# One score round instead of two in the attention steps of 9 to 12 key tiles

**Trace summary.** One profiled execution on the slowest core, in us unless ns is written; L12 is line 12 of the kernel. 1 busy time (PEld: TensorE's weight loads), 2 busy tenths in 40 slices (PEclk: granted clock), 3 DMA queues, 4 the chain that ended last, 5 costly groups with the idle time before them and its releaser, 6 DMA issues. The chain is left out here.

```text
span 2925.9 us, 67422 instructions
## 1 busy us (share of the span) xinstructions
PE 2712.4 (93%) x22514; PEld 2216.9 (76%) x22514; DVE 1687.0 (58%) x4625; ACT 1412.2 (48%) x2637; POOL 786.8 (27%) x817
## 2 busy tenths in 40 slices
PE   5999499999999999999999999999699899899898
PEld 4888377777777787777777777777678888788787
DVE  6888376566576567567567567667341531532522
ACT  2000256666666656666666666566243243243342
POOL 3666513423422432431440441341300000000000
PEclk9999799999999999999999999999899899899899
DMA  4776412112112202202202211211344444445344
GB/s 145 231 226 199 156 38 82 66 39 81 66 39 81 77 28 81 78 28 88 71 29 85 71 59 57 81 65 39 139 152 147 161 144 152 151 144 192 114 146 153
DMA packets 147990, 305.90 MB, mean 105 GB/s; under 512 B 20660, under 2 KB 63412, under 8 KB 141112
## 3 DMA queue, kind: packets, MB, share of 16 engines
q1 hardware_dynamic: 129592, 267.09, 26.5%
q10 hardware_dynamic: 18048, 34.25, 3.8%
HBM read 201.64 MB, written 99.61 MB: 103 GB/s over the span
## 5 line engine op out<-in xcount | busy, mean ns | idle before, releaser
L642 ACT ACTIVATE rows<-rows,row_min 128x256 f32<-128x256 f32 (+14 forms) x480 | 600.1, 1254 | 24.9 <-issue 17.7
L650 ACT ACTIVATE pt<-ps_t 128x512 f32<-128x512 f32 (+3 forms) x800 | 401.8, 536 | 408.7 <-PE ps_t L796 406.9
L796 PE MATMUL ps_t<-ident,rows 128*128 128x128 f32 x4320 | 575.9, 281 | 3.8
L816 PE MATMUL ps_v<-pt,v 128*64 128x128 f32 x8704 | 564.8, 278 | 8.8 <-DVE pt L712 8.6
L816 PEld LDWEIGHTS ps_v<-pt,v 128*64 128x64 f32 x8704 | 470.4, 137 | 115.5 <-issue 79.7
L796 PEld LDWEIGHTS ps_t<-ident,rows 128*128 128x128 f32 x4320 | 468.3, 141 | 89.7 <-issue 70.8
L698 DVE CUSTOM_DVE_ANT_0 rows<-ps_s,bias,row_min 128x512 f32<-128x512 f32 (+3 forms) x768 | 463.4, 648 | 72.4 <-PE ps_s L774 72.4
L712 DVE COPY pt<-ps_t 128x512 f32<-128x512 f32 (+2 forms) x480 | 280.2, 600 | 288.0 <-PE ps_t L796 282.4
L698 DVE CUSTOM_DVE_ANT_0 rows<-ps_s,bias 128x512 f32<-128x512 f32 (+2 forms) x482 | 300.2, 661 | 188.9 <-PE ps_s L774 188.8
L774 PE MATMUL ps_s<-k_hi,q_hi 64*128 64x512 f32 (+2 forms) x1284 | 283.1, 437 | 83.4 <-POOL k_lo L602 56.3
L774 PEld LDWEIGHTS ps_s<-k_hi,q_hi 64*128 64x128 f32 x1284 | 123.7, 188 | 156.0 <-issue 87.5
(11 more groups left out here) (111 smaller groups left out, 4080.5 us busy)
## 6 DMA issues: line engine op xcount, KB each, us to landing
slab_hi<-slab_scratch SPq DMA_DIRECT2D x100, 512.0 KB, 3.7
slab_lo<-slab_scratch SPq DMA_DIRECT2D x100, 512.0 KB, 4.5
qk_scratch<-turned_qk SPq DMA_DIRECT2D x272, 64.0 KB, 2.3
qk_scratch<-turned_qk ACTq DMA_DIRECT2D x272, 64.0 KB, 2.4
q_raw<-qk_scratch SPq DMA_DIRECT2D x17, 1024.0 KB, 5.5
k_raw<-qk_scratch SPq DMA_DIRECT2D x17, 1024.0 KB, 8.2
v<-v_scratch SPq DMA_DIRECT2D x17, 1024.0 KB, 10.3
v_scratch<-v_rows SPq DMA_DIRECT2D x16, 1024.0 KB, 4.6
```

What stands on the lines that cost most here:

```text
L642: act.activation(r, r, ACT.Exp, bias=row_min[:, t, head, last:last + 1], scale=-1.0, accum_out=row_sum[:, t, head:head + 1]).then_inc(expe ...
L650: act.activation(pt[:, t % 2, head, k0:k0 + k, :], ps_t[:, bank(e), 0:k * P].rearrange("p (k c) -> p k c", k=k), ACT.Copy).then_inc(out_by ...
L796: last = pe.transpose(ps_t[:, bank(e), j * P:(j + 1) * P], rows_of(t)[:, head, (k0 + j) * P:(k0 + j + 1) * P], ident[:])
L816: last = pe.matmul(ps_v[d, t % 2, :], v[:, u, k, d], pt[:, t % 2, head, k, :], start=k == 0, stop=k == t)
```

**Starting point.**

| | before |
|---|---|
| time, median of 3 runs (lowest to highest) | 2933.3 us (2928.6 to 2934.7) |
| profiled execution, its own time | 2928.93 us |
| its span | 2925.9 us |
| TensorE matmul busy | 2712.4 us (93%) |
| TensorE weight load busy | 2216.9 us (76%) |
| VectorE busy | 1687.0 us (58%) |
| ScalarE busy | 1412.2 us (48%) |
| GpSimd busy | 786.8 us (27%) |
| mean granted TensorE clock | 0.967 of full speed |

**Computes.**

```python
scores = jnp.einsum('bhqd,bhkd->bhqk', q, k) / jnp.sqrt(jnp.float32(f))
scores = scores + alibi[None]
scores = jnp.where(causal == 0, -1000000000.0, scores)
weights = jax.nn.softmax(scores, axis=-1)
attn = jnp.einsum('bhqk,bhkd->bhqd', weights, v).transpose(0, 2, 1, 3)
```

**Change tried.** Steps of 9 to 12 key tiles have three score units. They now form one round, ahead of the weighing, in place of a round of two and a round of one. Such scores are computed in steps t = 6 to 9 of the loop, for step t + 2. With one round, TensorE's loop makes all of the weighing of step t - 1 at once (`cut` is t) and then the transposes of head 0 and of head 1, one after the other; VectorE adds the bias of all three units before it empties any transpose bank. Steps of 13 to 16 key tiles, with four units, keep two rounds of two. ScalarE's order changes to match: for t = 6 to 9 both exponentials of step t + 1 and the copy of step t - 1's result now stand ahead of the emptying of head 0's transposes.

```diff
 def score_rounds(t):
 
-    return (len(score_units(t)) + 1) // 2 if t < NT else 0
+    return 0 if t >= NT else 1 if len(score_units(t)) < 4 else 2
 
 
 def round_units(t, r):
 
-    return range(2 * r, min(2 * r + 2, len(score_units(t))))
+    units = len(score_units(t))
+    return range(2 * r, 2 * r + 2) if units == 4 else range(units)
...
                     for t in range(NT):
-                        one_round = t < 6 or t >= NT - 2
+                        one_round = t < 10 or t >= NT - 2
                         if t + 1 < NT:
                             exp(n, t + 1, 0)
                         if one_round:
```

**Effect.** New time over old: 1.0275, so slower.

The changed kernel takes 3010.36 us (median of 4 runs, 3009.28 to 3015.91) against 2930.95 us for the kernel before in the same comparison (4 runs, 2926.8 to 2934.7). The ratio is 1.0275, with a 95% interval of 1.0255 to 1.0296: slower by 79.4 us. The profiled execution took 3010.7 us.

What follows compares the result with a forecast made beforehand. The prediction took TensorE to bound the kernel where the change acts. Its terms, 1.0 - 0.16 + 0.1 = 0.94 us a step over 64 steps, added 60 us to 2933.3, giving 2993 us, range 2970 to 3012.

Steps and rivals of the forecast that it cites:

- TensorE bounds the step, and a wait there is not made up: In the changed steps TensorE runs without long gaps while VectorE and ScalarE have idle time; TensorE makes up nothing later.
- TensorE stands 1.0 us more before unit 2: In step 6, TensorE waits from 1014.85 to about 1015.85 for VectorE to release unit 0, an estimated 1.0 us.
- One whole weighing gives back 0.16 us: In each changed step, 24 products in one go take 1.46 us against 1.62 for two halves, 0.16 us less.
- The ring of transpose banks costs 0.1 us: Transposing both heads in one go presses on three banks; step 5 showed 0.27 us held, counted as 0.1 us.
- ScalarE's exponentials keep their place, with slack: In the changed steps ScalarE's exponentials stay ahead of the transposes, with slack; no cost was added for them.
- All 64 steps cost the same: The 0.94 us a step was multiplied by 4 steps and 16 pairs, 64 steps, giving 60 us.
- The other side of the forecast: Larger hand-over costs, three fewer per step, and earlier release of unit 0 gain 0.15 us a step, about 2924 us; faster 0.03.

**Why the prediction was right on the mechanism and 17 us short on the time.**

The kernel took 3010.4 us where 2993 was forecast, inside the range of 2970 to 3012 by less than 2 us. The loss is 79 us where 60 was the sum. The direction and the mechanism were right; that the range held is in part luck, since a cost of 19 us was left out of the sum.

In each step of the attention loop TensorE computes scores in units of up to 512 keys, weighs values with products of 128 keys, and transposes exponentials. The main cause of the loss is that the third unit of a step of 9 to 12 key tiles (unit 2) shares its PSUM bank with the first (unit 0), and in the changed order TensorE reaches it before VectorE has added the bias to unit 0's two heads. TensorE then stands 0.86 to 1.04 us in each of 64 steps; read with eight output slots, where nothing else disturbs the wait, this is 58.3 us in all. With all three units at once but the weighing and transposes as before, the wait was the same 0.86 us and the kernel took 3027.9 us. With unit 2 moved behind half of the weighing and everything else as changed, the wait was gone from the regular steps and the kernel took 2948.6 us, 16 us over the kernel before instead of 79.

Point by point:

- *TensorE bounds the step, and a wait there is not made up.* Right. Steps 3 to 5 and 10 to 15 kept their length within 0.03 us, so the loss of a step stayed in the time.
- *TensorE stands 1.0 us more before unit 2.* Right. Counted as the forecast does, from the moment when the weighing used to start, unit 2 comes 0.93, 0.94, 1.10 and 0.94 us later in steps 6 to 9, mean 0.98. The idle time that the profile shows before it is a little less, 0.86, 0.87, 1.04 and 0.87 us, mean 0.91.
- *One whole weighing gives back 0.16 us.* Right: 24 products took 1.46 us to the next operation, against 1.62 for two halves.
- *The ring of transpose banks costs 0.1 us.* Right as a mean, wrong on where: the transposes of steps 6 to 9 took 0.07, -0.04, 0.28 and 0.17 us more than before, mean 0.12, so most of it falls in steps 8 and 9. The forecast took the figure from a step of the kernel before in which the weight load, and not the product, stood 0.27 us. The sum per regular step was 0.94 us, the measured mean 0.97, so these steps cost 62 us against the 60 forecast.
- *ScalarE's exponentials keep their place, with slack.* The place was wrong, the slack right on the whole. The exponential of head 1 was moved ahead of the emptying of head 0's transposes. The one new wait for ScalarE that shows is 0.22 us of TensorE in step 8. VectorE idles 2.10 us before it empties a transpose bank in step 6.
- *All 64 steps cost the same.* This step of the argument failed, and it carries the missing 19 us. The prediction took one undisturbed pair for all. In step 6 of nine pairs VectorE waits 3.2 to 11.4 us, 41.3 us in all, for an output slot that has not been stored yet, and everything behind it, the bias of unit 0 too, is late. In one such step before, TensorE had a half weighing and seven transposes to do ahead of unit 2 and stood 1.86 us; in the changed order it stood 3.56 us in such a step. Summed over these nine disturbed steps, TensorE's wait for VectorE was 26.9 us before; after, all 64 waits are 94.6 us, which is 36.3 us beyond the regular 58.3. The excess of these steps grew by more than that, from 38 to 57 us. The other 9 us go with the lower clock, which five of the nine steps had before and all nine have after; no run separates these two parts.

That last point is shown by runs and not only read. With eight output slots in place of four, every step 6 of the changed kernel came to 6.6 us, its attention stage ended 57.4 us earlier and it took 2936.5 us; the attention stage of the kernel before ended 39.2 us earlier with the same edit, and it took 2872.8 us. Between these two the distance was 63.7 us, the regular steps' 62 almost alone.

The other side of the forecast, a gain of 0.15 us a step from fewer changes between kinds of work, did not come: one whole weighing did save its 0.16 us, but it is small beside a bank that is not free.

Why the slot is late was read from the trace alone. In such a pair SyncE issues three loads of 1 MB at 1142.23, 1142.77 and 1143.47 and the store of step 0 at about 1144.3:

```profile
1142.23 0.35 SPq L529 DMA_DIRECT2D q_raw<-qk_scratch  x1
1142.77 0.33 SPq L529 DMA_DIRECT2D k_raw<-qk_scratch  x1
1143.47 0.33 SPq L532 DMA_DIRECT2D v<-v_scratch  x1
1144.29 10.29 SPq L571 DMA_DIRECT2D attn_scratch<-o_nat  x5
```

This store lands 9.3 us after its issue. Over the whole run the stores of `o_nat` take 1.8 us from issue to landing in the median and 11.1 us at most, and VectorE waits for them 9 times:

```profile
DMA attn_scratch<-o_nat: 41.3, 9
...
DMA to landing us min/median/max: 1.6/1.8/11.1
```

The Trainium skill says in "DMA: Bandwidth & Descriptors", section "Queues, rings and completion order", that on each DMA engine descriptors are consumed in ring order. The landing of a 64 KB store 9.3 us after its issue, right behind 3 MB on the same queue, agrees with it. In every pair of both kernels step 0's store landed about 0.2 us after the 1 MB load of `v` ahead of it, which fits too. The store takes 9 to 11 us in the other seven pairs too; there step 6 needs the slot later, 11 to 12 us after the issue, and nothing waits. Moving the store to another queue was not tried, so this link of the chain is argued.

**What to carry to other kernels.**

Before units of work are pulled together into one round, count the units against the buffers. Here the round had three units for two banks, so the release of the first bank came onto the producer's path, and it cost the time until the consumer was through with the first unit, less the producer's work on the second. About 0.8 us of other work between the second and the third unit hid all but 0.1 us of it.

An order with less work between the producer's steps also passes on more of every other delay of the consumer: the late store cost 38 us in the old order and 57 us in the new one. Read several iterations of the trace before a price is multiplied by their number, above all those where loads and stores meet; and where a consumer waits for a store, try more slots: in the kernel before, eight instead of four took 39 us off the attention stage.

**What the runs showed of the hardware that was not expected.**

The clock of TensorE was 1.00 of full speed (2.4 GHz) through an undisturbed step 6, its idle 0.86 us included, and 0.71 on average through one disturbed by a late store, where it fell to 1.2 GHz within an idle stretch of 3.56 us. At the lower level the same 24 products took 2.83 us instead of 1.53. That step was 5.4 us longer than an undisturbed one, and the longer wait is 2.7 us of it, so the lower clock cost about as much again. An idle stretch of 1.86 us in the kernel before was followed by the lower level too (12 products in 1.55 us instead of 0.88), but in four other disturbed steps of that kernel, with waits of 1.7 to 2.3 us, the clock stayed at 1.00. The Trainium skill states in "TensorE: Matmul & The Clock Gate", Part 1, that the throttled clock is the default state and that activity releases it; the rows agree, as the clock was back at 1.00 in the step behind the disturbed one.

Twice as many output slots made the feed-forward stage, which does not use them, shorter by 17.7 us in the kernel before (864.8 to 847.1) and by 19.8 us in the changed one (867.1 to 847.4). The traces show where: at three places, some 210 us apart, VectorE takes up the low part of the attention output (`ha_lo`) late, and TensorE waits for it. In the kernel before, one of these places and the sum of TensorE's wait in the stage:

```profile
2294.98 0.69 DVE L1132 TENSOR_TENSOR ha_lo<-ps_m,hb_hi 128x512 fp32r<-128x512 f32 x1 [4.00 <-ACT hb_hi L1058]
```

```profile
PE ps_m L1243 <- DVE ha_lo L1132: 10.1, 6, 2.2
```

ScalarE had written this operand 3.2 us before VectorE started on it. With eight slots VectorE starts there as soon as ScalarE is through, and the list has no such wait of TensorE; the three places together hold the 17.7 us. Why VectorE is late there the runs do not show. It nearly cancels in the distance between the two kernels, but it means that of the 57 us by which the profiled span of the kernel before is shorter with eight slots, 39 us are shorter attention and 18 us stay open.
